# Order in unit 3 of a two-layer conditioned attention kernel: V's upper part split around two rough products, maxima turned within V, half of the last y read ahead of a norm

### What is the reference?

```python
def _L1_cond_ref(x, emb, src_mask, ...):        # x (32, 128, 512), emb (32, 1024)
    xn = layer_norm(x, norm_w, norm_b)
    q = (xn @ q_w + q_b).reshape(Bx, Tx, H, -1)
    k = (xn @ k_w + k_b).reshape(Bx, Tx, H, -1)
    att = jnp.einsum('bnhl,bmhl->bnmh', q, k)
    att = att + (1.0 - mask) * -1000000.0
    att = jax.nn.softmax(att, axis=2)
    v = ((xn @ v_w + v_b) * src_mask[:, :, None]).reshape(Bx, Tx, H, -1)
    y = jnp.einsum('bnmh,bmhl->bnhl', att, v).reshape(Bx, Tx, Dx)
    e = jax.nn.silu(emb) @ emb_w + emb_b
    scale, shift = jnp.split(e[:, None, :], 2, axis=2)
    h = layer_norm(y, sb_norm_w, sb_norm_b) * (1.0 + scale) + shift
    h = jax.nn.silu(h) @ out_w + out_b
    return x + h
```

### Which lines change?

On TensorE, V's upper rows of sequence 1 of unit 3 are issued in two halves of four matmuls, one ahead of rough products 4 and 5 and one ahead of 6 and 7, where all eight stood ahead of product 4. Then come `turn_y(2, 0)`, `turn_max(1)`, V's lower rows and `turn_y(2, 1)`, where the order was V's lower rows, `turn_max(1)`, and both `turn_y`. On VectorE, the read-out of the first half of the last sequence's y stands ahead of the norm of the sequence before it, and `z_form(3, 1)`, `u_lower` and two `out_add` change places.

```diff
+            def last_v_upper(half):
+
+                if half == 0:
+                    pe.wait_ge(klo_done, C * 1 + 4)
+                for c in (2 * half, 2 * half + 1):
+                    for w in (w_hi, w_lo):
+                        nc.tensor.matmul(v_bank(3, 1), x_hi(c, 1), w[:, VW, c, :], start=(c == 0 and w is w_hi), stop=False)
+
...
             v_rows(3, 0)
             for n in range(C):
                 rough(1, n)
-            v_rows(3, 1)
-            for n in range(C, 2 * C):
-                rough(1, n)
+            last_v_upper(0)
+            rough(1, 4)
+            rough(1, 5)
+            last_v_upper(1)
+            rough(1, 6)
+            rough(1, 7)
+            turn_y(2, 0)
+            turn_max(1)
             v_rows_end(3, 1)
-            turn_max(1)
-            turn_y(2, 0)
             turn_y(2, 1)
...
             y_read_out(3, 0, 0)
             y_read_out(3, 0, 1)
+            y_read_out(3, 1, 0)
             y_norm(3, 0)
-            y_read_out(3, 1, 0)
             y_read_out(3, 1, 1)
             z_form(3, 0)
             y_norm(3, 1)
             u_form(3, 0, 0)
             u_form(3, 0, 1)
             u_lower(3, 0, 0)
-            z_form(3, 1)
             u_lower(3, 0, 1)
             out_add(2, 0)
+            z_form(3, 1)
+            out_add(2, 1)
             u_form(3, 1, 0)
             u_form(3, 1, 1)
             u_lower(3, 1, 0)
             u_lower(3, 1, 1)
-            out_add(2, 1)
             out_add(3, 0)
             out_add(3, 1)
```

### What does the profiler show before the change?

How to read it: one execution, slowest core, us unless ns; L and a number is a source line. 1 busy time by engine, 2 the same in 40 slices (tenths; PEclk the granted TensorE clock), 3 DMA queues, 4 the chain that set the end, 5 groups by cost and what they waited for, 6 DMA issues and landing times.

```text
span 178.9 us, 3966 instructions; the slowest of 8 cores (177.3 to 178.9 us)
## 1 busy us (share of the span) xinstructions
PE 167.8 (94%) x1256; PEld 134.7 (75%) x1256; DVE 121.8 (68%) x281; ACT 87.4 (49%) x136; POOL 60.6 (34%) x99
## 2 busy tenths in 40 slices
PE   5989999979989999899999999999999989999792
PEld 5989758568956888789696587768999766778571
DVE  5779899990787996798497497503253678426792
ACT  4789917547455554931542042773336006841440
POOL 6400298910589344051712221041225802001100
PEclk9999999999999999999999999999999999999999
DMA  4898988697352610529788960000022650000014
GB/s 136 251 296 292 297 253 276 204 255 221 131 139 97 192 42 0 171 73 312 170 195 277 185 153 4 0 0 4 4 48 69 113 123 4 0 4 4 0 59 176
DMA packets 12622, 23.39 MB, mean 131 GB/s; under 512 B 1205, under 2 KB 7349, under 8 KB 12602
## 3 DMA queue, kind: packets, MB, share of 16 engines
q1 hardware_dynamic: 12024, 22.04, 43.1%
q10 hardware_dynamic: 578, 1.10, 2.1%
HBM read 18.94 MB, written 1.05 MB: 112 GB/s over the span
## 4 chain that ended last, share of the span: by engine, by line
PE 66%; DVE 8%; DMA 8%; issue 7%; ACT 4%; POOL 3%; ACTq 1%; DVEq 0%; POOLq 0%; SPq 0%
PE bank_a L858 7%; PE bank_b L858 6%; DMA cols_sb<-cols 4%; PE bank_t L1041 4%; DMA raw<-stream 4%; PE bank_a L1109 4%; PE bank_b L1109 4%; PE bank_a L816 3%; PE bank_b L1020 2%; PE bank_y L1020 2%; PE bank_t L816 2%; POOL w_lo L436 2%; PE bank_a L879 2%; PE bank_y L987 2%; PE bank_t L879 2%
## 5 line engine op out<-in xcount | busy, mean ns | idle before, releaser
L436 POOL TENSOR_TENSOR w_lo<-raw,w_hi 128x512 fp32r<-128x512 f32 x18 | 23.4, 1325 | 38.6 <-ACT w_hi L520 23.0
L520 ACT CAST w_hi<-raw 128x1024 fp32r<-128x1024 f32 x16 | 16.0, 1043 | 3.3 <-PE bank_a L870 3.3
L858 PE MATMUL bank_a<-xT_hi,w_hi 128*128 128x256 f32 x48 | 12.5, 293 | 0.2 <-issue 0.2
L628 ACT ACTIVATE prob<-bank_a,score_off 128x512 f32<-128x512 f32 x8 | 5.4, 688 | 14.0 <-PE bank_a L1113 14.0
L858 PE MATMUL bank_a<-xT_hi,w_lo 128*128 128x256 f32 x48 | 12.0, 282 | 0.0
L407 POOL TENSOR_TENSOR y_rstd<-y_moments,eps 128x1 f32<-128x1 f32 x8 | 1.5, 190 | 29.7 <-DVE y_moments L1437 29.7
L442 POOL TENSOR_TENSOR v<-v,cols_sb 128x512 f32<-128x512 f32 x4 | 4.2, 1040 | 21.1 <-DVE v L1367 21.1
L1451 DVE TENSOR_SCALAR yz<-bank_y,film 128x128 f32<-128x128 f32 x26 | 8.7, 402 | 3.3 <-PE bank_y L987 3.3
L787 PE MATMUL bank_a<-ident 128*128 128x128 f32 x56 | 8.8, 330 | 1.9 <-POOL ident L452 1.9
L422 POOL TENSOR_TENSOR res<-res,wide_rows 128x512 f32<-128x512 f32 x8 | 10.5, 1337 | 0.0
L1424 DVE RECIPROCAL y_sum<-bank_y 128x16 f32<-128x16 f32 (+1 forms) x5 | 1.2, 232 | 13.3 <-PE bank_y L1150 13.3
(11 more groups left out here) (255 smaller groups left out, 478.4 us busy)
## 6 DMA issues: line engine op xcount, KB each, us to landing
raw<-stream SPq DMA_DIRECT2D x32, 512.0 KB, 6.5
q_wide<-qT SPq DMA_DIRECT2D x8, 256.0 KB, 6.0
wide_rows<-wide ACTq DMA_DIRECT2D x2, 512.0 KB, 6.2
k_wide<-kT SPq DMA_DIRECT2D x8, 128.0 KB, 3.0
out<-res SPq DMA_DIRECT2D x4, 256.0 KB, 2.2
res<-x SPq DMA_DIRECT2D x2, 256.0 KB, 3.4
res<-x SPq DMA_DIRECT2D x1, 512.0 KB, 12.2
cols_sb<-cols ACTq DMA_DIRECT2D x1, 46.0 KB, 7.2
```

What stands on the lines that cost most here:

```text
L436: nc.gpsimd.tensor_tensor(out=w_lo[:, m, 2 * h + j], in0=raw[:, slot_of(i), j * D:(j + 1) * D], in1=w_hi[:, m, 2 * h + j].bitcast(F32), op ...
L520: nc.scalar.copy(w_hi[:, m, 2 * h:2 * h + 2].rearrange("p c d -> p (c d)"), raw[:, slot_of(i)]).then_inc(w_upper, 1)
L858: return nc.tensor.matmul(out, w[:, m, c, f * P:(f + 1) * P], x[:, c].rearrange("p s t -> p (s t)"), start=start, stop=stop)
```

### How long did it take before?

| | before |
|---|---|
| time, median of 3 runs | 181.21 us (181.04 to 181.44) |
| the profiled execution: its time, its span | 180.66 us, 178.9 us |
| spans of the 8 cores | 177.3 to 178.9 us |
| mean granted TensorE clock, by core | 0.997 to 1.000 |
| PE (matmul) busy | 167.8 us, 94% |
| DVE (VectorE) busy | 121.8 us, 68% |
| ACT (ScalarE) busy | 87.4 us, 49% |
| POOL (GpSimd) busy | 60.6 us, 34% |
| the chain that ended last | PE 66%, DVE 8%, DMA 8%, issue 7%, ACT 4% |

### What happened to the run time?

The kernel needs nearly the same time, 0.36% less.

The changed kernel takes 180.56 us (median of 20 runs), the kernel before in the same rounds 181.40 us (median of 20). The ratio is 0.9964, 95% interval 0.9948 to 0.998: 0.65 us shorter (0.36% of 181.4), where 0.35 us was forecast. The ratio leaves out disturbed runs, such as one of 198.19 us of the kernel before, and is not the quotient of the two medians (0.9954, which would be 0.84 us); its interval allows 0.36 to 0.94 us.

A forecast was written before the change was run, and what follows sets the result against it. The prediction took TensorE to run almost without a gap where the change acts, its order setting the end. Gains of 0.13 us at the scores and 0.22 in the tail sum to 0.35, from 181.21 to 180.86 us, range 180.4 to 181.3.

The forecast's parts named there:

- The last maximum comes 0.29 us earlier: Unit 3, before the exact scores: with V's upper part split, the last maximum ends at 145.94 us in place of 146.23.
- The wait of TensorE for that maximum: Unit 3, ahead of the turned maxima: TensorE waits 0.75 us for the last maximum in place of 0.41.
- The scores gain only 0.13 us: End of unit 3: the exact scores start near 147.63 us in place of 147.76, 0.13 us earlier.
- the 0.21 us of idle time ahead of the scores: TensorE's wait before the exact scores: should go, with V's lower part (0.92 us) and four turns (0.46) filling it.
- The read-ahead fits in the idle time before the norm: Tail, VectorE: reading half of y takes 1.18 us, fits 1.13 us idle without delaying the norm; next z 1.16 us earlier.
- TensorE's stop ahead of the last products: Tail, TensorE: the second stop, for u of sequence 1, grows longer and takes most of the gain.
- The last z gains 0.22 us: Tail, VectorE: z of sequence 1 starts 1.16 - 0.94 = 0.22 us earlier, near 169.87 us.
- The last products follow z at the old distance: Tail, TensorE: the last eight products move with z of sequence 1, to 172.50 us for 172.72.
- the tail's term: The tail's share of the forecast gain: 0.22 us, the second part of the sum.
- The strongest way to slower: Tail, VectorE: the half read ahead delays the norm or maxima by about 0.3 us, ending near 181.5; slower overall 0.08.

### Why the direction was right and the size was half

**The main cause.** The kernel became 0.65 us faster (ratio 0.9964, interval 0.9948 to 0.998) in two independent places. In front of the exact scores of the last pair, 0.26 us: V's upper part is split around two rough products, so that the last maximum ends that much sooner, and everything from it to the scores takes as long as before. In the tail, 0.39 us: half of the last y is read in time in which VectorE was idle, which earns 1.17 us at z of the sequence before, and the new place of the last z, behind one more lower part and an addition, gives most of it back. The two sizes are distances between rows of the traces, the same on all eight cores within 0.06 us; the times alone allow 0.36 to 0.94 us for the sum, and with TensorE's part of the change alone the ratio was already 0.9966. With TensorE's part, the read-ahead and z left in its place, the kernel took 179.27 us for 181.33, ratio 0.9909; with z moved and no read-ahead 181.57, ratio 1.0024.

**The last maximum comes 0.29 us earlier: right, 0.26 measured.** The distance from the first rough product to the turned maxima fell from 7.39 to 7.13 us, on every core within 0.02. The wait of TensorE for that maximum was forecast at 0.75 us and is 0.65.

**The scores gain only 0.13 us: wrong by half, 0.26 measured.** The forecast priced the stretch behind the last maximum by TensorE's work in it (the turned maxima, V's lower part at 0.92 us and four turns at 0.46) and came to 1.69 us from the maximum's end to the scores, 147.63 - 145.94. In the traces it is 1.54 us before and after, in the median of the cores. TensorE's work fits, since the scores follow the first of those four turns by 0.36 us (147.26 - 146.90), but it isn't what sets the stretch. The shift is: VectorE makes its two parts, and the scores start 0.36 us behind the end of the second, 147.40 before (147.12 + 0.28) and 146.90 after (146.62 + 0.28). Of the kernel before, on its slowest core (L1097 the turned maxima, L1406 the second part of the shift, L1109 the scores):

```profile
146.36 0.27 PE L1097 MATMUL bank_b<-ident,shift_q 128*32 128x128 f32 x1 [0.41 <-DVE shift_q L1397]
...
147.12 0.28 DVE L1406 TENSOR_TENSOR shift_rows<-bank_b,shift_rows 32x128 bf16<-32x128 f32 x1
...
147.76 0.93 PE L1109 MATMUL bank_a<-q_wide,kT 128*128 128x512 f32 x3 [0.21 <-issue]
```

That distance is 0.36 to 0.39 us on every core of all eight kernels run, whatever work TensorE has there. The scores also wait for the spread q (`q_wide`), which comes by DMA. It isn't what holds them, but it has come close: its last transfer landed 0.30 to 0.55 us ahead of the end of the shift before the change, and 0.03 to 0.37 us ahead after it.

The forecast also took the 0.21 us of idle time ahead of the scores for time to be gained by moving the turned maxima within V. It did go, but nothing came of it. With that move alone the wait ahead of the turned maxima was 0.91 us in place of 0.41, since V's lower part (1.09 us) had stood there and four turns of y (0.60) took its place, and the scores started 8.80 us behind the first rough product for 8.79. With the split alone they started at 8.54, all of the gain to within 0.01 us.

The Trainium skill states in "TensorE: Matmul & The Clock Gate", section "Step-by-step: what each phase is for", that matmuls stay in program order and only weight loads are pulled ahead. The trace with the move alone agrees: V's lower part needs no maximum, yet it stood behind the waiting turn for those 0.91 us.

**The read-ahead fits in the idle time before the norm: right.** From the first read-out of the last y to the norm it is 3.98 us before and after, and the 1.13 us of idle time are gone from the norm's row. The forecast put 1.18 us of work into these 1.13, and it fits by luck as much as by reckoning: the read-out starts 0.12 us behind the start of the operation before it (162.05 for 161.93), ahead of that one's recorded end, and its last row ends at 163.29 with the norm at 163.27, so that no room is left. z of sequence 0 came 1.17 us earlier, with 1.16 forecast, and the output products of sequence 0 with it. TensorE's stop ahead of the last products was to grow from one that it had before. It had none: those of sequence 0 end at 172.70 us and the last ones start at 172.72, with no idle time in the row; after, it is 0.74 us.

**The last z gains 0.22 us, since 0.94 us of VectorE's work is put ahead of it: right, 0.23 measured.** Both halves of that difference were shown apart: with the read-ahead and no reordering z stood 9.14 us behind the first read-out (for 10.31 before), with the reordering and no read-ahead 11.24. Whether the lower part or the addition costs more of the 0.94 us was not run apart.

**The last products follow z at the old distance: wrong, and with it the tail's term, 0.22 for 0.41 at the products.** The forecast carried the 2.63 us from z to its products over from before. But before, a lower part and an addition of 0.68 us stood between z and u on VectorE, and the addition ended 1.65 us behind the start of z, the half of the tanh that u needs 1.29: u followed z by 1.58 us, without idle time. Of the kernel before (L1451 z, L596 the tanh, L1475 the addition, L1460 u):

```profile
170.96 0.73 ACT L596 ACTIVATE z_tanh<-yz 128x256 f32<-128x256 f32 x2 [0.34 <-DVE yz L1451]
171.06 0.68 DVE L1475 TENSOR_TENSOR res<-bank_a,res 128x512 f32<-128x512 f32 x1
...
171.67 0.75 DVE L1460 SCALAR_TENSOR_TENSOR yz<-z_tanh,yz 128x256 f32<-128x256 f32 x2
```

In the new order one addition stands there and ends about as that half of the tanh does (1.32 and 1.29 us behind z): 1.39 us. With that one addition moved behind u and nothing else of VectorE's order changed, u followed by 1.39 us too, and the products started 12.78 us behind the first read-out for 12.94; that was one run, read by its distances.

**The strongest way to slower, 181.5 us,** had the reordering paid and the read-ahead not earned. The kernel with the reordering and without the read-ahead took 181.57 us, ratio 1.0024. It did not come about because the norm wasn't put off.

The two sizes missed, 0.13 for 0.26 and 0.22 for 0.39 at the end, lie on the same side, so that the sum came out at 0.35 for 0.65 us.

### What carries over to other kernels?

- On an engine that runs in order, a wait that disappears behind moved work has to be looked for at the place the work came from: follow the one chain (last maximum, turn, shift, scores) and see whether its first link moves. Only the split moved it.
- Price a stretch by what sets its end. Here that was VectorE's shift and the 0.36 us behind it, not TensorE's work in between. In those 0.36 us TensorE takes up three waits one after another, for the shift, for `q_wide` and for a constant; the trace has them 0.04, 0.15 and 0.25 (on some cores 0.28) us behind the end of the shift. Putting the wait for the constant first might give back 0.1 us, with the split alone; that is an estimate from these distances, and no such kernel was run.
- Ask what stands right behind the wait that is shortened. With the last maximum 0.26 us earlier, the last transfer of `q_wide` lands as late as 0.03 us ahead of the shift, so a still earlier maximum would probably soon gain nothing more here; that wasn't run.
- When a step is brought forward, check what now stands between each producer and the next consumer on the same engine. Here a lower part and an addition were put ahead of the last z and ate 0.76 of 1.17 us. The best order of those run was the read-ahead without that; the read-ahead together with the addition moved behind the last u, which gained 0.16 us by itself, was not run.
- A distance between two rows holds in a new order only if nothing in between was set by the engine's own queue. If the consumer's row shows no idle time before it, as with the last u before the change, the queue set it and the distance may shrink.

### What did the runs show of the hardware?

Distances between rows of one stage repeat within 0.06 us over the eight cores of a kernel, and one that no kernel changes, from the exact scores to the first read-out of the last y, is 12.02 to 12.05 us on all cores of all eight kernels, while the start of the same stage varies by 1.8 us over the cores of one run (137.20 to 138.97 us for the first rough product before). A change of 0.2 us can thus be read off one trace by distances, where 12 runs gave the time an interval of 0.4%: the kernel with TensorE's part alone had a ratio of 0.9966, interval 0.9945 to 0.9987, for 0.25 us in its trace.

A turn of 32 columns that has waited for VectorE is cheap on TensorE but not free. Its successor starts 0.02 us behind it when it is a V product (145.88 for 145.86), but the four V products then take 1.17 us, for 1.09 where they wait for nothing; it starts 0.13 us behind it when it is a turn of y (146.34 for 146.21).

Back to back on VectorE, an addition recorded at 0.68 us lets the next one start after 0.60 us (173.42 and 174.02 us on the slowest core before), so recorded times add up to more than the stretch takes.
